# The 32 nearest keys by a bitonic network, weights divided by ScalarE, and the triangle by a minimum, in a two-layer kernel

## The edit

- Threshold: for all 16 tiles of a batch at once, VectorE folds columns 0 to 31 with 64 to 95, and sorts the two halves of 32 columns by compare-and-exchange stages (a maximum and a minimum, each of 512 elements per partition). There are 15 such stages; then one maximum of both halves gives the 32 largest, and a reduction by minimum the threshold. The exact removal stays for the four tiles of the first batch, which pass through the network too.
- Distances and weights are held for three batches, so distances run three batches ahead.
- ScalarE multiplies the weights by the inverse sums (16 instructions a batch) and scales the queries (8 a batch); GpSimd no longer does either.
- The query norms come after the first batch of distances, and the first values before. Gather and the product that feeds the decoder come ahead of the quantisation of the feed-forward input.
- The triangle matmuls of layer 0's attention go. VectorE takes a minimum of the exponentials with an array that is 0 above the diagonal and huge elsewhere, two instructions of 256 elements per partition in each diagonal unit, before TensorE reads them. VectorE's other work in the attention is given out to fixed units, and the quantisation of the weights is cut in two.

```diff
+        keep = arena[:, ARENA - P:ARENA]
...
+            def mask(n):
+                qc, g, kt = units[n]
+                at = (kt - 4 * qc) * P
+                for pair in range(2):
+                    k = 2 * n + pair
+                    v.wait_ge(sem("probs_ready"), k + 1)
+                    own = probs[:, k % 4, :, at:at + P]
+                    v.tensor_tensor(own, own, keep[:, :].unsqueeze(1).to_broadcast([P, 2, P]), ALU.min)\
+                        .then_inc(sem("probs_masked"), 1)
+            def copy_sums(n):
+                v.wait_ge(sem("probs_used"), last_unit(n // NG, n % NG) + 1)
                 if n >= 2:
                     v.wait_ge(sem("acc_turned"), n - 1)
                 v.tensor_copy(acc_sb[:, n % 2, :], bank(ACC_BANK)).then_inc(sem("acc_copied"), 1)
+            def attended(n):
...
+            for n, (qc, g, kt) in enumerate(units):
+                group = qc * NG + g
+                if kt >= 4 * qc:
+                    mask(n)
+                if kt == 0 and group > 0:
+                    copy_sums(group - 1)
+                if kt == 2 and group > 0:
+                    attended(group - 1)
+                if qc > 0:
+                    if (g, kt) == (0, 4):
+                        turn_vector(v, "o", qc - 1, 1.0, TURN_BANK)
+                    if (g, kt) == (0, 5):
+                        add_attended(v, qc - 1)
+                    if (g, kt) == (0, 6):
+                        rms_rows_vector(v, "m", qc - 1)
+                    if (g, kt) == (1, 5):
+                        turn_vector(v, "m", qc - 1, w("n2"), TURN_BANK)
+                    if (g, kt) == (2, 5):
+                        route_shift_vector(v, chain, qc - 1)
+                    if (g, kt) == (3, 3):
+                        route_choose_vector(v, chain, qc - 1)
+                    if qc == NCH - 1 and (g, kt) in ((1, 6), (2, 6)):
+                        fp4_weights_vector(v, chain, g - 1)
+            last = NCH - 1
+            copy_sums(NG * NCH - 1)
+            attended(NG * NCH - 1)
+            turn_vector(v, "o", last, 1.0, TURN_BANK)
+            add_attended(v, last)
+            rms_rows_vector(v, "m", last)
...
             v.tensor_copy(trib[:, :], w("tri")).then_inc(sem("tri_ready"), 1)
+            v.tensor_scalar(keep[:, :], w("tri"), 0.0, -3.0 * NEG, ALU.is_ge, ALU.mult).then_inc(sem("tri_ready"), 1)
+            v.wait_ge(sem("tri_ready"), 2)
...
-                diagonal = kt >= 4 * qc
                 at = (k % 3) * 1024
                 for j in range(2):
                     rows = slice(HB * j, HB * j + KSTK)
                     i = pe.matmul(ps[:, at + j * CH + q0:at + (j + 1) * CH], k_stack[rows, slot, kt * P:(kt + 1) * P],
-                                  q_stack[rows, qc % 2, slot, q0:CH], start=True, stop=not diagonal)
-                if diagonal:
-                    for j in range(2):
-                        i = pe.matmul(ps[:, at + j * CH + q0:at + j * CH + q0 + P], identb[:, :], trib[:, :],
-                                      start=False, stop=True)
+                                  q_stack[rows, qc % 2, slot, q0:CH], start=True, stop=True)
                 i.then_inc(sem("scores_ready"), 1)
+            masked = 0
             for k in range(3):
                 scores(k)
             for n, (qc, g, kt) in enumerate(units):
                 scores(2 * n + 3)
                 scores(2 * n + 4)
-                pe.wait_ge(sem("probs_ready"), 2 * n + 2)
+                if kt >= 4 * qc:
+                    masked += 2
+                    pe.wait_ge(sem("probs_masked"), masked)
+                else:
+                    pe.wait_ge(sem("probs_ready"), 2 * n + 2)
...
-        near = D.take([2, 16, WK])
-        weight_odd = D.take([16, WK])
+        near = D.take([3, 16, WK])
+        weight_more = D.take([2, 16 * WK])
+        ranks = D.take([2, 16 * FOLD])
...
-            v.wait_ge(sem("q_norm_ready"), NCH)
-            v.tensor_scalar(ctx_T[:, :], ps[:, 0:T], 0.01, None, ALU.max).then_inc(sem("q_norm_held"), 1)
...
-                nb = near[:, b % 2, :, :]
+                nb = near[:, b % 3, :, :]
                 exact = EXACT if b == 0 else 0
...
+                if b == 0:
+                    remove_first(v, nb)
+                    v.wait_ge(sem("q_norm_ready"), NCH)
+                    norms = ps[:, NORM_BANK * 512:NORM_BANK * 512 + T]
+                    v.tensor_scalar(ctx_T[:, :], norms, 0.01, None, ALU.max).then_inc(sem("q_norm_held"), 1)
+                    v.tensor_scalar(heb_T[:, :], norms, 0.04, 0.1, ALU.is_gt, ALU.mult).then_inc(sem("q_norm_held"), 1)
+                least_chosen(v, b, nb)
                 v.wait_ge(sem("closeness_ready"), b + 1)
                 for i in range(16):
-                    o = weight[b % 2][:, i, :]
+                    o = weight[b % 3][:, i, :]
                     if i < exact:
                         v.scalar_tensor_tensor(o, left_all[:, i, :], 0.5 * GONE, o, ALU.is_lt, ALU.mult,
                                                accum_out=w_sum[:, i:i + 1]).then_inc(sem("tile_summed"), 1)
                     else:
-                        v.scalar_tensor_tensor(o, nb[:, i, :], top8[:, i, 7:8], o, ALU.is_ge, ALU.mult,
+                        v.scalar_tensor_tensor(o, nb[:, i, :], least[:, i:i + 1], o, ALU.is_ge, ALU.mult,
                                                accum_out=w_sum[:, i:i + 1]).then_inc(sem("tile_summed"), 1)
                 v.wait_ge(sem("tile_summed"), 16 * (b + 1))
                 chain(v.tensor_scalar(w_sum[:, :], w_sum[:, :], 1e-8, None, ALU.add))
                 if b > 0:
-                    v.wait_ge(sem("weights_ready"), b)
+                    v.wait_ge(sem("weights_ready"), 16 * b)
...
+        def remove_first(v, nb):
+            v.wait_ge(sem("near_copied"), EXACT // 4)
...
+        RUNS = 5
+        TILE = RUNS + 1
+        def rank_strides(m):
+            order = list(range(m, RUNS + 1)) + [TILE] + list(range(m - 1, -1, -1))
+            strides, at = {}, 1
+            for bit in reversed(order):
+                strides[bit] = at
+                at *= 16 if bit == TILE else 2
+            return strides
+        def rank_view(buffer, at, dims):
+            a = ranks[:, buffer, :]
+            return bass.AP(a.tensor, a.offset + at, [list(a.ap[0])] + dims)
+        def half_cleaner(v, m, k, source, target):
+            inner, outer = rank_strides(max(m if k < m - 1 else m - 1, 2)), rank_strides(max(m, 2))
+            dims = []
+            for bit in sorted((j for j in range(TILE + 1) if j not in (m, k)), key=lambda j: -outer[j]):
+                count, one, two = 16 if bit == TILE else 2, inner[bit], outer[bit]
+                if dims and dims[-1][1] == one * count and dims[-1][2] == two * count:
+                    dims[-1] = [dims[-1][0] * count, one, two]
+                else:
+                    dims.append([count, one, two])
+            read = [[inner[m], 2]] + [[one, count] for count, one, _ in dims]
+            rest = [[two, count] for count, _, two in dims]
+            low, high = rank_view(source, 0, read), rank_view(source, inner[k], read)
+            v.tensor_tensor(rank_view(target, outer[k], [[outer[m] - outer[k], 2]] + rest), low, high, ALU.max)\
+                .then_inc(sem("ranked"), 1)
+            v.tensor_tensor(rank_view(target, 0, [[outer[m] + outer[k], 2]] + rest), low, high, ALU.min)\
+                .then_inc(sem("ranked"), 1)
+        def least_chosen(v, b, nb):
+            at = 33 * b
+            v.wait_ge(sem("near_copied"), 4 * (b + 1))
+            folded = ranks[:, 1, 0:16 * BQ].rearrange("p (t c) -> p t c", t=16)
+            v.tensor_tensor(folded, nb[:, :, FOLD:WK], nb[:, :, 0:BQ], ALU.max).then_inc(sem("ranked"), 1)
+            v.wait_ge(sem("ranked"), at + 1)
+            low, high = (a.rearrange("p t (a r) -> p t a r", a=2) for a in (nb[:, :, BQ:FOLD], folded))
+            st = rank_strides(2)
+            rest = [[st[RUNS], 16]]
+            v.tensor_tensor(rank_view(0, st[0], [[st[TILE], 16], [st[1] - st[0], 2]] + rest), low, high, ALU.max)\
+                .then_inc(sem("ranked"), 1)
+            v.tensor_tensor(rank_view(0, 0, [[st[TILE], 16], [st[1] + st[0], 2]] + rest), low, high, ALU.min)\
+                .then_inc(sem("ranked"), 1)
+            n = 0
+            for m in range(2, RUNS + 1):
+                for k in range(m - 1, -1, -1):
+                    v.wait_ge(sem("ranked"), at + 3 + 2 * n)
+                    half_cleaner(v, m, k, n % 2, (n + 1) % 2)
+                    n += 1
+            v.wait_ge(sem("ranked"), at + 3 + 2 * n)
+            one, two = (ranks[:, n % 2, 16 * BQ * j:16 * BQ * (j + 1)] for j in range(2))
+            chosen = ranks[:, (n + 1) % 2, 0:16 * BQ]
+            v.tensor_tensor(chosen, one, two, ALU.max).then_inc(sem("ranked"), 1)
+            v.wait_ge(sem("ranked"), at + 4 + 2 * n)
```

(113 more changed lines are left out.)

27 lines of the change are left out of this document (13 added, 14 removed).

## What the kernel has to compute

```python
# layer 0, attention
scores = jnp.einsum('bhqd,bhkd->bhqk', q, k) * HD ** (-0.5)
scores = jnp.where(causal[None, None], scores, -jnp.inf)
attn = jax.nn.softmax(scores, axis=-1)
...
# layer 1, attention: NH = 8, HD = 16, WIN = 64, K = 32
q = jax.nn.relu(jnp.einsum('btd,nde->btne', x, encoder_query))
v = jax.nn.relu(jnp.einsum('btd,nde->btne', x, encoder_value))
...
for h in range(NH):
    kw = q_h[:, idx, :]                      # the last 64 tokens of each
    diff = kw - q_h[:, :, None, :]
    wsq = diff * diff * metric[:, h][:, None, None, :]
    dist = jnp.sqrt(wsq.sum(-1) + 1e-08)
    dist = jnp.where(mask[None], dist, jnp.inf)
    neg, loc = jax.lax.top_k(-dist, k_act)   # the 32 nearest
    infl = jnp.exp(-topd)
    infl = infl / (infl.sum(-1, keepdims=True) + 1e-08)
    context = jnp.einsum('btk,btkd->btd', infl, nv)
    gate = (q_norm > 0.2).astype(q_h.dtype)
    context = context + gate * 0.1 * (qhat @ Hm)
    outs.append(q_h * context)
```

## Where the time went without the edit

| what | value |
|---|---|
| time, median of 3 runs | 1202.42 us (1199.23 to 1202.82) |
| the profiled execution, its own time | 1204.78 us |
| its span in the trace | 1203.0 us |
| PE busy | 873.0 us (73%) |
| DVE busy | 794.0 us (66%) |
| ACT busy | 658.5 us (55%) |
| POOL busy | 267.0 us (22%) |

### One profiled run, no edit

The page is one execution under the profiler, slowest core; times in us unless marked ns, Lnnn a source line. Parts: engine busy times, 40 slices in busy tenths (PEclk is TensorE's granted clock), DMA queues, the critical chain, the costliest instruction groups (busy, mean ns, idle before and its releaser), DMA issues. The chain is left out here.

```text
span 1203.0 us, 17501 instructions
## 1 busy us (share of the span) xinstructions
PE 873.0 (73%) x6283; PEld 432.3 (36%) x6283; DVE 794.0 (66%) x2602; ACT 658.5 (55%) x1027; POOL 267.0 (22%) x153
## 2 busy tenths in 40 slices
PE   3764676766765399999999999994776677461764
PEld 1221232322333133222222235662565555351454
DVE  6759999999988212114110115446697999999897
ACT  6654545555446368899999983223564433340431
POOL 2015957566640000000000000001142222101000
PEclk7866999989897589999999999997787676775688
DMA  5000000000002652020000000000000000000000
GB/s 203 0 1 0 1 1 0 1 0 1 0 1 60 111 99 34 3 27 1 1 1 1 1 1 1 1 1 1 2 1 1 2 2 1 2 2 1 1 10 26
DMA packets 14122, 18.13 MB, mean 15 GB/s; under 512 B 1119, under 2 KB 12831, under 8 KB 13775
## 3 DMA queue, kind: packets, MB, share of 16 engines
q1 hardware_dynamic: 14030, 16.97, 6.3%
HBM read 12.47 MB, written 4.49 MB: 14 GB/s over the span
## 5 line engine op out<-in xcount | busy, mean ns | idle before, releaser
L1118 ACT ACTIVATE arena<-ps 128x1024 f32<-128x1024 f32 (+3 forms) x320 | 262.8, 915 | 36.5 <-PE ps L1167 30.9
L811 POOL TENSOR_TENSOR arena<-arena 128x1024 f32<-128x1024 f32 x64 | 152.1, 2378 | 86.6 <-DVE arena L454 61.2
L454 DVE TENSOR_TENSOR_SCAN arena<-ps,arena 128x512 f32<-128x512 f32 x128 | 155.0, 1253 | 0.5 <-ACT ps L567 0.4
L1167 PE MATMUL ps<-arena 128*32 128x512 f32 (+3 forms) x1280 | 153.1, 551 | 0.0
L745 PE MATMUL ps<-arena,pack 128*128 128x512 f32 x256 | 130.2, 632 | 2.7 <-DVE arena L461 2.7
L1147 PE MATMUL ps<-arena 51*128 51x512 bf16 (+3 forms) x640 | 108.6, 359 | 29.3 <-ACT arena L1118 14.4
L567 ACT ACTIVATE ps<-arena 128x512 f32<-128x512 f32 x128 | 87.1, 689 | 41.5 <-DVE arena L454 41.2
L732 PE MATMUL ps<-arena 96*128 96x512 bf16 x128 | 41.4, 405 | 93.0 <-DVE arena L461 81.1
L1000 DVE COPY arena<-ps 128x512 f32<-128x512 f32 x16 | 11.1, 692 | 134.2 <-PE ps L1167 134.2
L270 POOL TENSOR_SCALAR ms<-ms 128x4 f32<-128x4 f32 x12 | 3.2, 269 | 365.2 <-DVE hn L306 345.6
L553 ACT ACTIVATE arena<-ps 128x512 f32<-128x512 f32 x64 | 38.2, 597 | 81.9 <-PE ps L732 81.9
(11 more groups left out here) (300 smaller groups left out, 1720.3 us busy)
## 6 DMA issues: line engine op xcount, KB each, us to landing
arena<-k_parts_dram SPq DMA_DIRECT2D x48, 64.0 KB
arena<-q_parts_dram SPq DMA_DIRECT2D x48, 64.0 KB
pack<-in_pack_dram SPq DMA_DIRECT2D x1, 1600.0 KB, 9.8
q_parts_dram<-arena SPq DMA_DIRECT2D x4, 384.0 KB, 4.2
k_parts_dram<-arena SPq DMA_DIRECT2D x4, 384.0 KB, 11.0
pack<-in_pack_dram SPq DMA_DIRECT2D x1, 1238.5 KB, 12.2
out_dram<-x SPq DMA_DIRECT2D x4, 256.0 KB, 2.3
pack<-in_pack_dram SPq DMA_DIRECT2D x1, 833.5 KB, 4.8
```

Of the source, the lines that this page charges most:

```text
L454: v.tensor_tensor_scan(states[:, it % 2, hf, :], bank(DECAY_BANK + hf), inflow[:, it % 2, hf * TC:(hf + 1) * TC], first, ALU.mult, ALU.add ...
L811: g.tensor_tensor(inflow[:, it % 2, :].rearrange("p (a t) -> p a t", a=2), du[:, :, c * TC:(c + 1) * TC], b_wide[:, it % 2, :].unsqueeze(1 ...
L1118: s.activation(probs[:, k % 4, :, q0:CH], b[:, :, q0:CH], ACT.Exp, scale=HD ** -0.5)\
L1167: i = pe.matmul(ps[32 * hh:32 * hh + VW, ACC_BANK * 512 + q0:(ACC_BANK + 1) * 512], vp[:, kt, at:at + VW], probs[:, (2 * n + hh // 2) % 4, ...
```

## Expected

The prediction took VectorE to pace the windowed attention, and TensorE to be 94% busy in the diagonal stretch of layer 0's attention. It summed 1202 - 6 (window) - 7 (attention) to about 1189 us, range 1168 to 1213.

## Measured

Run time went up by 1.3%.

The changed kernel takes 1212.99 us (median of 6 runs, 1207.98 to 1220.29), the kernel before 1198.2 us (median of 6, 1191.26 to 1202.82). The ratio is 1.013, 95% interval 1.0085 to 1.0175: slower by about 15 us. The profiled execution after took 1220.29 us with a span of 1218.5 us; its span is 15.5 us longer than that before. It was the slowest of the six, so stages of the traces compare to within some 2 us: the batches, 239.0 us here, took 236.8 us in a kernel whose only edit sits behind them.

A forecast was written before the change was run, and what follows sets the result against it.

The forecast's parts named there:

- The step that failed: Windowed attention: VectorE sets the pace and the change works on exactly that engine; the window comes to about -6 us.
- GpSimd's leaving: Windowed attention, borders of batches: VectorE operations no longer stretch, some 1.8 us at each of seven borders, 13 us gained.
- The strongest slower way that the prediction named: Network's short, strided runs stream 0.1 us slower per instruction, some 26 us over eight batches, ending near 1215 us; slower 0.20.
- The network's cost: Ranking on VectorE: 21.8 us a batch against 22.2 before, about 3 us less over eight batches; extra exact removal costs 6.
- its 6 us: Windowed attention as a whole: the forecast's terms for the window come to about -6 us.
- GpSimd holding VectorE up: First network of the windowed attention: GpSimd's two remaining large products meet it, +5 us.
- The start of the stage: Start of the windowed attention: moving the query norms off it saves about 4 us.
- The tail: End of the windowed attention: the gather idles where quantisation used to fill in, +3 us.
- The attention: Layer 0's attention: dropping 256 small matmuls helps TensorE, the minimum adds about 0.5 us latency, partly hidden; -7 us expected.

## Review

### Why the prediction was wrong

The prediction was 1189 us (1168 to 1213) and a faster kernel; the measured kernel took 1213 us and was 1.3% slower than the one before.

**The main cause.** The change lets ScalarE divide the weights (4.3 us a batch) and scale the queries (3.3 us a batch). ScalarE was not busy, 18.8 of the 40 us from 1000 to 1040 us before, but in the windowed attention it takes turns with TensorE in a closed chain: divide, turn and multiply by values, distances of a later batch, closeness, scaling, divide. One turn became 34.5 us, longer than VectorE's own work of 27 to 31 us in five of the seven intervals (36.7 us in the two with a quantisation), and VectorE waited 17.8 us in the batches before gathering contexts. With both jobs left out and done by no engine, and all else kept, those waits vanished, the time from the first batch's sums to the eighth's went from 239.0 to 218.9 us and the kernel took 1196.6 us against 1213. With the network replaced by the old rounds, and ScalarE's jobs kept, that time was 243.6 us and VectorE waited 37.7 us before gathers: VectorE's work was hardly the pace any more.

**The step that failed.** The prediction said that VectorE sets the pace in the windowed attention and read the gain from GpSimd's leaving (13 us) off VectorE's borders. The moved work stood in its sum at nothing: it never followed that work to the engine that received it, where it cost 16.4 us. The rows for it were at hand: in the trace before, ScalarE waited 62.3 us for distances and 48.9 us for transposes between 880 and 1110 us, the mark of an engine with much idle time and no freedom. The strongest slower way that the prediction named, short strided runs in all network instructions, was not the one.

**The network's cost, the second failed step.** The prediction put 21.8 us for the 33 instructions (its own terms, 15 pairs of 1.3 and 2.1 us, add up to 21.6) against 22.2 us for the rounds and their fold, a gain of 3 us over eight batches. The network took 22.8 us: pairs came at 1.33 us against 1.3, and the first pair, whose output steps by 64 elements, took 1.07 us an instruction where the others take 0.69. The larger error is on the other side. The 22.2 us held 4.29 us for a fold, read in a batch where GpSimd held it up; in four of seven batches it took 0.8 us. Rounds and folds took 144.7 us over the seven intervals, the network 159.3 us, 14.6 us more, and with GpSimd silent a batch of rounds and fold is 18.8 us, 4 us less than the network. That the first pair's step makes its price is not tested by itself; no other stage's innermost output step is above 2 elements. The Trainium skill, SBUF — State Buffer, section "Door 1: The DMA port swizzle", says that float32 operands can step up to 4 elements for free; the trace agrees as far as it goes, since the network's later stages, with steps of 2 or runs of 2 to 16 elements, show no such cost.

**GpSimd's leaving, the right number from another place.** The prediction took 1.8 us at each of seven borders, from one product of 128x512. Over the seven intervals that product was held up once. The rest came from elsewhere: two additions into the residual lost 1.1 us each, and two sets of four normalisations took 6.9 and 3.5 us where they take 1.1 after the change. Together with the product that is 12.1 us, near the 13 by luck; the folds' 12.9 us come on top and are part of the comparison above. Against each other, 14.6 us for the network and 12.1 us for GpSimd leave VectorE's own work slightly longer, 216.7 us before and 218.9 us without ScalarE's jobs. That the whole is still 5.5 us shorter than before in that case comes from 7.8 us of waits for copied distances, gone now that distances run three batches ahead. And that kernel, 1196.6 us, is no faster than the attention's part alone, 1195.2 us: the window's part would not have given its 6 us even with ScalarE's jobs free.

**GpSimd holding VectorE up, right.** VectorE's instructions with two inputs in SBUF stand still while GpSimd works: 5.02 and 4.92 us in the changed kernel's first network, where I had put 5 us in all and about 8.6 us were lost. The normalisations, with one tensor and two columns of scalars, were held too. With both products put back on GpSimd the kernel took 1230.4 us. The Trainium skill, SBUF — State Buffer, section "Who interferes with whom", states such a lock, against GpSimd instructions that read SBUF; these traces agree, and the old `max` and `match_replace` instructions, with one tensor from SBUF, were not held: they kept their step of 0.32 us a tile under a GpSimd product of 3.60 us.

**The start of the stage, wrong sign.** I credited 4 us for the norms off the start. The ranking of the first batch did begin 16.6 us sooner (125.3 us behind the last exponential instead of 142.0), but from there to its inverse sums it took 50.4 us instead of 28.7: the exact removal 6.7 us, a wait of 4.2 us for the norms, 4.4 us for two instructions on them, and 31.4 us for the network with the hold by GpSimd. In all it became 5.1 us longer.

**The tail, right.** I put 3 us, it was 4.4: VectorE idles 8.9 us for the last contexts, then quantises while the decoder's product is ready. With the quantisation put back ahead of the last gather this part took 17.1 instead of 22.7 us.

**The attention, right.** I forecast 7 us; the attention's part alone made the kernel 5.2 us faster (1195.2 against 1200.4 us). In the trace of the changed kernel the last exponential came 9.4 us earlier. TensorE's busy time there fell from 283 to 252 us, and the minimum's 0.42 us stayed mostly hidden; ahead of the products with the values TensorE now stands still for 15.8 us, 11.7 of them behind the minimum.

**What stays open.** Which of ScalarE's two jobs weighs more was not tried. Nor do the runs part the order of the two engines from the amount of ScalarE's work: an order with two of four distance groups earlier shortened a turn by about 2 us and changed no time that can be measured, in part because it gave TensorE a second group at half clock, 4.8 us instead of 2.6, in each turn. The old rounds with neither GpSimd nor ScalarE doing the two jobs were not run.

### What to carry to other kernels

Before work is moved to an idle engine, read what ends that engine's idle time: if it waits in turns with another engine, its free time is not free, and each microsecond goes into the length of the turn. Add up one whole turn of every such loop, with the moved work in it, and compare it with the period of the engine that sets the pace. Here the turn was 34.5 us after the change against a period of 32 us before it (224.5 / 7); without the 7.6 us that moved it is, as an estimate, 27 us, and the loop was harmless.

Read an instruction's cost in several rounds of a loop before it goes into a sum: the fold read in one batch was 4.3 us, most of it another engine's hold, and the typical one 0.8 us.

### What the runs showed of the hardware

- A VectorE maximum or minimum of 128x512 float32 takes 0.69 us at a pitch of 0.61 us behind an independent one and 0.73 us behind one it depends on. With an output step of 64 elements it takes 1.07 us.
- A ScalarE copy with a scale takes 0.27 us pitch for 128x96 (16 in 4.34 us) and 0.40 us for 128x256 (8 in 3.29 us); the same division was one GpSimd instruction of 2.75 us.
- A group of distances on TensorE takes 2.6 us at full granted clock (2.4 GHz) and 4.8 us at half of it (1.2 GHz). In each turn of the kernel after, TensorE ran no matmul for 11 us, then the contexts and most of the first group of distances at half clock, and the rest at full.
- VectorE's threshold of the 32 largest of 64 columns for 16 tiles takes 18.0 us by four rounds of `max` and `match_replace`, without the fold, and 22.8 us by the network of 33 instructions, with it.
